# An attention hybrid: its convolution stage ordered by hand for each engine, with split weights and fewer fillers

### What does this kernel compute?

```
g, th, ph = conv1x1(x, Wg), conv1x1(x, Wt), conv1x1(x, Wp)      # 32 channels each, with biases
x = conv1x1(softmax(th^T ph) g, Wo) + x                          # "conv" attention, per batch
t = tokens(x)
t = t + causal_attention(layer_norm(t))                          # 4 heads of 16, W_attn, W_proj
t = t + mixture(layer_norm(t))                                   # 8 experts, 2 hidden layers, batch norm, relu
out = from_tokens(t)
```

### What does the change do?

- `pack_conv` is loaded in two transfers: the 256 columns of `th4` first, then the other 258 columns with a semaphore of their own. `pack_ident` follows as the third transfer on ACT's queue.
- Five load fillers in place of ten. The first projection has one filler between its halves and one behind them. The filler ahead of step 2 goes; that ahead of step 1 stays.
- The product `conv_g` by `conv_woT` moves behind the first projection on PE, and its copy behind the first `f_tmp` on ACT.
- Each engine gets a written list `front` for the steps ahead of slot 7; `schedule` gives the rest. On DVE the layer norm's statistics are a step of their own (3.05), and the remainders of batch 2 come ahead of the maximum of batch 1. Statistics and normalising of batch 3 come behind batch 1's queries and keys.
- The transposed scores go to `s1t` (A's third bank and Q[0] in turn), the products of step 3 to PR[1], M, Q[1] and M. The waits change with the banks.
- Steps 5 and 9 (values and output projection) are made on column halves: eight records in place of four.
- The residuals of batches 2 and 3 alternate.

The core of the diff:

```diff
-        FILL = {"loads": 10, 1: 1, 2: 1}
+        FILL = {"loads": 5, 0: 1, 1: 1}
+        pv1 = [... for bank in (PR[1], M, Q[1], M)]
+        s1t = [(A[:, 2, :], Q[0])[b % 2] for b in range(B)]
# ACT
-            act.dma_start(packs["conv"][:, :], a["pack_conv"]).then_inc(conv_in, 16)
+            act.dma_start(packs["conv"][:, 0:2 * P], a["pack_conv"][:, 0:2 * P]).then_inc(conv_in, 16)
+            act.dma_start(packs["conv"][:, 2 * P:], a["pack_conv"][:, 2 * P:]).then_inc(conv_vx_in, 16)
             act.dma_start(packs["ident"][:, :], a["pack_ident"]).then_inc(ident_in, 16)
-            act.wait_ge(vx_w, 1)
-            copy(conv_vx[:, 0:C], Q[1][0:C + 1, 0:C]).then_inc(vxw_ok, 1)
+            front = ((0, 0), (0.1, 0), (0, 1), (0.1, 1), (0, 2), (0.1, 2), (2, 0), (0, 3), (0.1, 3), (2, 1), (2, 2), (4, 0),
+                     (2, 3), (5.1, 0), (5.2, 0), (4, 1), (5.6, 0), (5, 0))
+                if step == 0.1:
+                    if b == 0:
+                        act.wait_ge(vx_w, 1)
+                        copy(conv_vx[:, 0:C], Q[1][0:C + 1, 0:C]).then_inc(vxw_ok, 1)
# DVE
+            front = ((0, 0), (1, 0), (0, 1), (0, 2), (1, 1), (1, 2), (2, 0), (0, 3), (3, 0), (3.05, 0), (1, 3), (3.1, 0),
+                     (3, 1), (3.05, 1), (3, 2), (3.1, 1), (5.1, 0), (3, 3), (3.05, 2))
# PE
+            front = ((0, 0), (0.1, 0), (0, 1), (0.1, 1), (1, 0), (0, 2), (0.1, 2), (2, 0), (1, 1), (2.1, 0), (1, 2), (0, 3),
+                     (0.1, 3), (2, 1), (3, 0), (1, 3), (2.1, 1), (2, 2), (2.1, 2), (3, 1), (2, 3), (3, 2), (4, 0), (2.1, 3),
+                     (5.1, 0), (3, 3), (5, 0), (4, 1), (5.5, 0))
                     for i in range(2):
                         last = mm(Q[b % 2][:, i * N:(i + 1) * N], conv_th4[:, i, :], x1[:, b, :])
+                        if b == 0 and i == 0:
+                            keep_busy(0, M[:, :])
                     last.then_inc(f_ps, 1)
+                    if b == 0:
+                        keep_busy(0, M[:, :])
+                    if b == 0:
+                        pe.wait_ge(conv_vx_in, 16)
+                        mm(Q[1][0:C + 1, 0:C], conv_g, conv_woT).then_inc(vx_w, 1)
                 if step == 2:
-                    pe.wait_ge(f_split, 2 * min(b + 2, B))
+                    pe.wait_ge(f_split, 2 * (3 if b == 1 else b + 1))
                 if step == 3:
-                    pe.wait_ge(m1_ok, min(b + 2, B))
+                    if b == 2:
+                        pe.wait_ge(f_split, 2 * B)
+                    if b == 3:
+                        pe.wait_ge(t1_ok, 2)
# steps 5 and 9, here step 9
-                        last = mm(Q[0][:, n * C:(n + 1) * C], yT[b][:, n * P:(n + 1) * P], attn_proj)
+                        for t in range(2):
+                            last = mm(Q[0][t * C:(t + 1) * C, n * C:(n + 1) * C],
+                                      yT[b][:, n * P + t * C:n * P + (t + 1) * C], attn_proj)
# the residuals of batches 2 and 3
-            for b in range(SB, B):
-                residual(b)
+            residual(SB, SB + 1)
```

More of the change, by code:

```diff
@@ L1 @@
 from contextlib import ExitStack
+import itertools
 import numpy as np
@@ L282, in slot_of @@
                 return FFN_SLOT[step] if b == 0 else None
[L283 to L288, removed]
+            if step in BATCH_OF:
+                return FRONT_SLOTS if b == BATCH_OF[step] else None
             if step in (10, 10.2) and (b == 2) != (step == 10.2):
@@ L292, in slot_of @@
                 return None
-            if step < CONV_STEPS:
-                return int(step) + b
             return ATTN_SLOT[step] + 2 * b
         def schedule(*order):
-            for slot in range(SLOTS):
+            for slot in range(FRONT_SLOTS, SLOTS):
                 for step in order:
@@ L363, in root @@
                                    ALU.pow).then_inc(ln[i]["s_pow"], 1)
-            for step, b in schedule(9, 6, 10, 10.2, 7, 0.9, 1, 3):
-                if step in (0.9, 1):
+            front = ((1, 0), (1, 1), (1, 2), (3, 0), (1, 3), (3, 1), (3, 2))
+            for step, b in itertools.chain(front, schedule(9, 6, 10, 10.2, 7, 3)):
+                if step == 1:
                     if b == 0:
@@ L417, in xT_copy @@
                 copy(out, bank[:, 0:N]).then_inc(ln[i]["s_TT"], 1)
-            for step, b in schedule(8, 10.2, 11.3, 0, 0.1, 2, 5.1, 5.2, 10, 8.2, 5, 11.0, 11.1, 5.6, 7, 11.2, 12.0, 12.2, 4):
+            front = ((0, 0), (0.1, 0), (0, 1), (0.1, 1), (0, 2), (0.1, 2), (2, 0), (0, 3), (0.1, 3), (2, 1), (2, 2), (4, 0),
+                     (2, 3), (5.1, 0), (5.2, 0), (4, 1), (5.6, 0), (5, 0))
+            for step, b in itertools.chain(front, schedule(8, 10.2, 11.3, 5.1, 5.2, 10, 8.2, 5, 11.0, 11.1, 7, 11.2, 12.0, 12.2, 4)):
                 if step == 0:
@@ L554, in normed @@
                                     ALU.subtract, ALU.mult).then_inc(l["s_xs"], 1)
-            for step, b in schedule(6, 8.1, 6.1, 6.2, 3.2, 0.9, 1, 3, 0, 5.1, 5.3, 3.1, 9, 12.1, 9.1, 12.3, 8, 7, 2):
+            front = ((0, 0), (1, 0), (0, 1), (0, 2), (1, 1), (1, 2), (2, 0), (0, 3), (3, 0), (3.05, 0), (1, 3), (3.1, 0),
+                     (3, 1), (3.05, 1), (3, 2), (3.1, 1), (5.1, 0), (3, 3), (3.05, 2))
+            for step, b in itertools.chain(front, schedule(6, 8.1, 6.1, 6.2, 3.1, 5.1, 5.3, 3.05, 3.15, 9, 12.1, 9.1, 12.3, 8,
+                                                           7)):
                 if step == 0:
@@ L577, in _ @@
                     i.then_inc(t1_ok, 1)
+                if step == 3.05:
                     layer_norm(0, b, t1[b], t1_ok)
-                if step in (3.1, 3.2):
+                if step in (3.1, 3.15):
                     normed(0, b, t1[b])
@@ L689, in transposed, with residual @@
                 last.then_inc(ln[i]["s_T"], 1)
-            def residual(b):
-                pe.wait_ge(t2_ok, b + 1)
+            def residual(*batches):
+                pe.wait_ge(t2_ok, batches[-1] + 1)
                 for n in range(NB):
-                    side = (b % SB) * C
-                    mm(sums[b // SB][side:side + C, n * P:(n + 1) * P], t2[b][:, n, :], ident, start=(n == 0),
-                       stop=False)
+                    for b in batches:
+                        side = (b % SB) * C
+                        mm(sums[b // SB][side:side + C, n * P:(n + 1) * P], t2[b][:, n, :], ident, start=(n == 0),
+                           stop=False)
             def first_layer(s, q):
@@ L723, in second_layer @@
                     last.then_inc(layer_ps[s], 1)
-            for step, b in schedule(8, 10.2, 6, 8.1, 8.15, 0.9, 3, 0, 0.1, 1, 2, 2.1, 5.1, 5, 10, 8.2, 8.25, 11.0, 7, 7.1, 5.5, 9,
-                                    11.2, 12.0, 12.2, 9.9, 4):
+            front = ((0, 0), (0.1, 0), (0, 1), (0.1, 1), (1, 0), (0, 2), (0.1, 2), (2, 0), (1, 1), (2.1, 0), (1, 2), (0, 3),
+                     (0.1, 3), (2, 1), (3, 0), (1, 3), (2.1, 1), (2, 2), (2.1, 2), (3, 1), (2, 3), (3, 2), (4, 0), (2.1, 3),
+                     (5.1, 0), (3, 3), (5, 0), (4, 1), (5.5, 0))
+            for step, b in itertools.chain(front, schedule(8, 10.2, 6, 8.1, 8.15, 5.1, 5, 10, 8.2, 8.25, 11.0, 7, 7.1, 9, 11.2,
+                                                           12.0, 12.2, 9.9, 4)):
                 if step == 0:
                     pe.wait_ge(x_in[min(b, 1)], 16)
+                    if b == 0:
+                        pe.wait_ge(conv_in, 16)
                     if b == 1:
@@ L746, in _ @@
                     last.then_inc(vx_ps, 1)
-                if step in (0.9, 1):
+                if step == 1:
                     if b > 1:
                         pe.wait_ge(m1_ok, b - 1)
-                    if b > 2:
-                        pe.wait_ge(t1_ok, b - 2)
                     if b == 0:
```

32 lines of the change are left out of this document (17 added, 15 removed).

### What did one profiled run look like?

The page is one execution under the profiler, slowest core; times in us unless marked ns, Lnnn a source line. Parts: engine busy times, 40 slices in busy tenths (PEclk is TensorE's granted clock), DMA queues, the critical chain, the costliest instruction groups (busy, mean ns, idle before and its releaser), DMA issues.

```text
span 76.0 us, 1446 instructions
## 1 busy us (share of the span) xinstructions
PE 66.5 (87%) x535; PEld 43.6 (57%) x535; DVE 47.9 (63%) x145; ACT 36.1 (47%) x74; POOL 15.9 (21%) x27
## 2 busy tenths in 40 slices
PE   3999984958896989999999999799959999999960
PEld 1328963946774774676667765457246274556520
DVE  2020668988589799089759955980551964799460
ACT  0604543072375067407640954249754458697500
POOL 3000033333320591041033203260312300000000
PEclk9999999999999999999999999999999999999999
DMA  0895000000000000000000000000000000000003
GB/s 5 238 301 237 0 0 0 0 0 0 9 0 4 0 0 0 0 9 0 0 0 0 0 0 9 0 0 4 0 0 0 0 0 9 0 0 0 0 34 103
DMA packets 961, 1.83 MB, mean 24 GB/s; under 512 B 120, under 2 KB 569, under 8 KB 955
## 3 DMA queue, kind: packets, MB, share of 16 engines
q1 hardware_dynamic: 732, 1.54, 6.2%
q10 hardware_dynamic: 222, 0.21, 1.1%
HBM read 1.48 MB, written 0.26 MB: 23 GB/s over the span
## 4 chain that ended last, share of the span: by engine, by line
PE 64%; DVE 13%; issue 8%; ACT 8%; POOL 3%; POOLq 0%; ACTq 0%
PE A L667 27%; PE M L667 15%; PE Q L667 10%; PE PR L667 8%; ACT p L456 4%; DVE m L599 3%; DVE m L595 3%; PE Q L687 2%; DVE m L565 2%; DVE th_s L495 2%; DVE ph_s L495 2%; POOL diag L307 1%; ACT h L412 1%; POOL ln_rs L362 1%; POOL xsum L392 1%
## 5 line engine op out<-in xcount | busy, mean ns | idle before, releaser
L307 POOL TENSOR_TENSOR diag<-neg_ident,m 128x256 fp32r<-128x256 f32 (+1 forms) x8 | 6.6, 826 | 21.6 <-DVE m L565 13.4
L362 POOL TENSOR_TENSOR ln_rs<-ln_var,half 128x2 f32<-128x2 f32 x8 | 5.6, 700 | 21.0 <-DVE ln_var L538 21.0
L412 ACT ACTIVATE h<-PR,bn_c,bn_s 128x256 f32<-128x256 f32 (+1 forms) x13 | 7.8, 637 | 2.1 <-PE PR L667 2.0
L402 ACT ACTIVATE qk_tmp<-PR 128x512 fp32r<-128x512 f32 x8 | 4.3, 594 | 7.5 <-PE PR L667 7.5
L456 ACT ACTIVATE p<-A 128x512 f32<-128x512 f32 (+1 forms) x8 | 6.0, 808 | 2.9 <-PE A L667 2.9
L552 DVE TENSOR_SCALAR ln_xs<-t,ln_mv,ln_rs 128x128 f32<-128x128 f32 x16 | 4.8, 343 | 3.3 <-POOL ln_rs L362 3.3
L667 PE MATMUL M<-warm 128*128 128x512 bf16 x10 | 4.4, 629 | 1.2 <-DVE warm L497 1.2
L667 PE MATMUL M<-p,v 128*32 128x256 f32 (+1 forms) x64 | 4.9, 333 | 0.4 <-ACT p L456 0.2
L599 DVE TENSOR_REDUCE m<-A 128x4 f32<-128x1024 f32 x4 | 4.9, 1214 | 0.0
L595 DVE TENSOR_REDUCE m<-A 128x4 f32<-128x512 f32 x4 | 2.8, 691 | 3.0 <-PE A L667 2.8
L402 ACT ACTIVATE f_tmp<-Q 128x512 fp32r<-128x512 f32 x4 | 2.4, 598 | 4.7 <-PE Q L667 4.7
(11 more groups left out here) (134 smaller groups left out, 138.8 us busy)
## 6 DMA issues: line engine op xcount, KB each, us to landing
pack_ffn<-in_pack_ffn_dram SPq DMA_DIRECT2D x1, 712.0 KB, 5.9
pack_attn<-in_pack_attn_dram SPq DMA_DIRECT2D x1, 276.0 KB, 3.9
out_dram<-o_sb SPq DMA_DIRECT2D x2, 128.0 KB, 1.7
x<-in_x_dram SPq DMA_DIRECT2D x1, 195.0 KB
pack_conv<-in_pack_conv_dram ACTq DMA_DIRECT2D x1, 130.5 KB
pack_ident<-in_pack_ident_dram ACTq DMA_DIRECT2D x1, 70.0 KB, 3.6
x<-in_x_dram SPq DMA_DIRECT2D x1, 65.0 KB
```

Of the source, the lines that this page charges most:

```text
L307: return engine.tensor_tensor(out, neg_ident[:, :].unsqueeze(1).to_broadcast([P, n, P]), m.unsqueeze(2).to_broadcast([P, n, P]), ALU.mult)
L362: pool.tensor_tensor(ln[i]["rs"][b][:, :], ln[i]["var"][b][:, :], half[:, 0:NB], ALU.pow).then_inc(ln[i]["s_pow"], 1)
L402: return act.activation(out, in_, ACT.Copy)
L412: act.activation(out, bank, ACT.Relu, bias=bn_c[:, i, q:q + 1], scale=bn_s[:, i, q:q + 1]).then_inc(relu_ok[s], 1)
```

### What were the times without the change?

| | us |
|---|---|
| median of 3 runs | 77.64 |
| lowest and highest | 77.51, 77.99 |
| the profiled execution, its own time | 77.84 |
| its span (first to last instruction) | 76.0 |
| PE busy | 66.5 (87%) |
| DVE busy | 47.9 (63%) |
| ACT busy | 36.1 (47%) |
| POOL busy | 15.9 (21%) |

### What was predicted before the run?

The prediction took the chain of PE, DVE and ACT hand-overs, set by the first 24 us, as the bound. 77.84 - 0 - 1.6 - 0.4 - 0.1 = 75.74, less 0.2 to the median: 75.5 us, range 74.4 to 76.9.

### What happened to the run time?

Run time went down by 3.4%.

| | us |
|---|---|
| median of the 4 executions first timed | 77.28 |
| all four | 74.96, 75.06, 79.51, 81.74 |
| kernel before, beside them | 77.51, 77.64, 77.99, 83.13 |
| ratio to the kernel before | 0.9664, 95% interval 0.9607 to 0.9721 |
| profiled execution, its span | 81.74, 79.9 |

The account below looks back on a forecast made before the run.

Parts of the forecast that it names:

- rival D: At the start and in the lists: data there when fillers end, records overlap more; 74.9 us, chance 0.15.
- Part 1: Start, split load and fillers: earlier `f_tmp` lost again to the weights' copy; gain 0, from +0.4 to -1.3 us.
- Part 2: Engine lists from 9.2 us on: step 5.1 comes earlier; gain 1.6 us, bounds 0.9 and 2.4.
- Part 3: Batch 3's statistics and normalising fit DVE's hole ahead of the attention's maximum of batch 1; cost 0, up to 0.5 us.
- Part 4: Column halves gain 0.4 us at projections of batches 2 and 3, bounds 0 and 0.9; alternating residuals 0.1.
- B: At the start: 2.4 GHz comes later, because PE pauses at 3.34 and for the weights' copy; 76.6 us, chance 0.15.
- C: In the front: low clock level lasts past 9.3 us, to about 12; 1.3 us slower, 78.9 us, chance 0.06.

Follow-up runs that it names:

- b1: The changed kernel timed again without an edit: 74.97 to 81.9 us, five of six executions late (78.4 us or more).
- d1: The changed kernel once more without an edit, to profile its start: 79.65, 81.06 and 75.38 us; the 79.65 was traced.
- b4: The changed kernel without the two fillers in and behind the first projection: 78.85 to 80.51 us, all six late, ratio 1.0217 to the kernel before.
- c1: The changed kernel with seven load fillers in place of five: 75.13 to 80.33 us, one of six late, ratio 0.9755 to the kernel before.
- c4: The changed kernel with ten load fillers, values and output projection on whole columns, residuals one after the other: 76.46 to 81.19 us.
- d4: The changed kernel with ten load fillers on 64 rows in place of five on 128: 81.68 to 83.73 us, all four late, ratio 1.0568.
- b3: The changed kernel with ten load fillers in place of five: 75.7 to 76.73 us, none of six late, ratio 0.9839 to the kernel before.
- d2: The changed kernel with nine load fillers and none in or behind the first projection: 75.41 to 80.45 us, four of six late.
- b2: The changed kernel, five load fillers, with values and output projection on whole columns, residuals one after the other: 75.83 to 82.18 us, five of six late.
- c2: The changed kernel with ten load fillers and the weights' product and copy first, as in the kernel before: 75.32 to 83.08 us, two late.
- c3: The changed kernel with ten load fillers and DVE's maximum of batch 1 ahead of batch 2's remainders: 77.94 to 78.56 us, ratio 1.0094.
- d3: The changed kernel with five float32 load fillers, 256 columns on 128 rows: 76.09 to 77.39 us, none of ten late, ratio 0.9897.

### Why was the prediction right, and where it was not?

**The number.** 75.5 was forecast; 75.03 follows from the ratio and lies in the range of 74.4 to 76.9, nearer to rival D's 74.9 than to the forecast. That holds for executions that reach 2.4 GHz in time. That two of the four first timed did so was luck: over all that were run, the changed kernel was late in 9 of 13 (four first timed, b1, d1). By its own signs the prediction failed in these, "above all if the low level lasts". The kernel before was late too: in 1 of 4 beside the first timing, 2 of 11 beside b1 to b4, 6 of 11 beside c1 to c4, 9 of 19 beside d1 to d4, in all 18 of 45, most of them with a fallen clock. The rates vary so much from chip to chip that they can't be given as constants of the kernels; b1 and the kernel before beside it (5 of 6 against 2 of 11) are the fairest pair.

The parts add up. From the spans (before 76.0; the good executions of the changed kernel 73.1 and 73.3; c1 74.0; b3 74.3; d2 73.6):

| | start (filler ahead of the scores) | start to 5.1 | scores to end |
|---|---|---|---|
| before | 8.55 | 11.96 | 49.35 |
| b3, ten fillers | 9.15 | 10.27 | 48.72 |
| c1, seven | 8.79 | 10.27 | 48.74 |
| d2, nine and none between | 8.40 | 10.28 | 48.77 |

**Part 1, the start: the term of the sum that was mis-sized.** I had 0, between +0.4 and -1.3. From 77.64 to 75.03 it is 2.61 us; the other two parts take 1.69 and 0.61 of it and leave 0.3 of gain for the start. Against the profiled execution of before, which lay 0.2 above the median, 2.9 us less of span leave 0.6. The first lies within my bounds, the second a little outside. That is worked out, not seen, since no good execution with five fillers was profiled, and its cause stays open. One candidate is that I let the projection run at 1.2 GHz up to 5.6: in b3 the level came ahead of 5.3, so it can come before the projection has ended. The other is the landing. PE waited for the first half of `pack_conv` until 3.92, 3.71 and 3.67 (after, b1, b2), which fits my 3.7, but in d1 and b4 it didn't wait at all (3.35, 3.38), which is rival D's case. Rival D's 2.9 us use figures that the Trainium skill, page "DMA: Bandwidth & Descriptors", section "Anatomy of one DMA", gives for transfers issued by GpSimd; these go out on ACT's queue, and three of five traces have the landing later.

That the copy's place loses what the early `f_tmp` wins was right: PE waits 0.3 us for it in after and b3, and in c2, at the same level, step 0.1 would start 0.3 us earlier. That the third place of `pack_ident` costs nothing was right in its trace (5.96) and in b3 and c3, where the first use of it came at 7.01 and 7.49, 2.0 and 2.5 us later than before and not the 0.8 that I had counted as covered. It was covered there because ten fillers hold the scores back to 9.1. In the thirteen traces of the new order the first use lies between 5.55 and 7.85. The scores follow it by 1.5 us at the least (b3: 7.01 to 8.35, and 0.14 until PE sees it); in a good execution of the changed kernel, whose scores I estimate near 8.1 (9.15 less 1.1), a landing after 6.6 would hold them up. No trace here shows such a case.

**Part 2, the lists: right in mechanism and size.** 1.69 against 1.6, and the points lie where I put them. Counted from the first maximum (DVE, here b3, with the first use of `pack_ident` and the hole of part 3):

```profile
7.01 0.23 DVE L503 TENSOR_SCALAR neg_ident<-pack_ident 128x128 f32<-128x128 f32 x1 [5.74 <-DMA pack_ident<-in_pack_ident_dram]
...
9.81 0.69 DVE L571 TENSOR_REDUCE m<-A 128x2 f32<-128x512 f32 x1 [1.46 <-PE A L674]
...
30.23 0.60 DVE L555 TENSOR_SCALAR ln_xs<-t,ln_mv,ln_rs 128x128 f32<-128x128 f32 x2 [0.81 <-POOL ln_rs L361]
...
31.53 0.69 DVE L602 TENSOR_REDUCE m<-A 128x4 f32<-128x512 f32 x1 [0.30 <-PE A L674]
```

The projection of batch 3 comes 2.83 us behind it (forecast 3.0), the transposes 8.64 (8.9), step 5.1 9.61 (9.8), the attention scores 13.22 (13.35). c3 shows that undoing the place of the remainders of batch 2 alone costs 1.16 of it.

**Part 3: right.** Statistics and normalising of batch 3 fit into DVE's hole, and 0.30 us of idle time are left ahead of the maximum at 31.53; I had 0.2.

**Part 4: right, a little small.** 0.61 against 0.5; only the projections of batches 2 and 3 count (0.21 for the one, about 0.34 for the other, where I had 0.2 each), the residuals give 0.05 instead of 0.1.

**The rivals.** B and C were one thing, and my chances for them were far too low: 0.15 and 0.06. "Against it stands that PE has more work without a pause after 6.9 than the fillers gave" is the sentence that failed. PE did have that work, up to 21.5 us and without a pause worth the name, and the level did not come. I had taken work for work. b3 against b1 (none of six late against five of six, same chip) shows that the number of load fillers matters, and d4 against d3 and b3 that their rows do. That the real work fails to bring the level because its first half is mostly products on 65 rows is argued from this, not shown: no run gave the projections 128 rows. The late traces agree with it. In five of the six the level rose in a stretch without any product on 65 rows (in the first trace it begins at 18.67), in d1 within a projection, right behind such a stretch. B's first reason, the pause at 3.34, isn't needed: d1 and b4 were late without it. C's price (1.3 us slower) was too small: 81.74 against 77.64, since the low level lasted to 21.9 us and not to 12. What decides between a good and a late execution of one and the same kernel was not settled, and neither was what the single fillers and the pause of 0.3 us for the copy do to the level.

No version here beats the changed kernel's best executions. Ten load fillers with the new lists (76.1, none of six late) beats the kernel before by 1.6% and gives up 1.1 us of the best case against 5 us of the worst. That none was late is no promise: on another chip, where the kernel before was late in six of 11, the two variants c2 and c4 with ten fillers were late in two of six and one of six. Seven fillers on that chip had a lower best and one late execution in six. The five float32 fillers (d3, none of ten late where the kernel before was late in nine of 19) are the best attested, and only 1% faster than the good executions of the kernel before.

### What carries over to other kernels?

Fillers bought a clock level here, and taking them out was a bet that the real work would buy it as well. Ask how many rows that work uses, and time enough executions to see both levels before a saving of half a microsecond is believed. When two traces are compared step by step, take the level's share off everything ahead of the step, the fillers too (c2). In lists written by hand, find the one entry that feeds the longest chain (here the remainders of batch 2) and put it ahead of the one that waits anyway. Small products on column halves pay only where the engine behind them waits for PE.

### What did the runs show of the hardware?

- Ten load fillers on 64 rows of the array left TensorE at 1.2 GHz in 4 of 4 executions (82 to 84 us); ten on 128 rows brought 2.4 GHz in 6 of 6 (b3), five in float32 on 128 rows in 10 of 10 (d3); one trace of each, the others by their times. In the changed kernel PE worked from 7.5 to 21.5 us, with the projections on 65 rows, at the lower level.
- A wait of 1.42 us in the middle of the front was followed by a fall of the level (granted clock 0.50 from 16 to 18 us) in c3; with waits of 0.25 and 0.39 there was none in the fronts of c1, c2, b3 and d2, and none in the kernel before, whose longest wait in the front is 0.96.
- The granted clock reads 1.00 in traces whose products take twice as long (the changed kernel's, up to 21.9 us). It showed the fall in c3, but not a level that had not come yet.
- Eight records on 64 by 64 tiles take 0.38 us where four on 64 by 128 take 0.58 (the output projection in b3 and in c4, both at 2.4 GHz).
- The transfer of `pack_ident`, issued third on its queue at 1.74 or 1.75 us, was first used at 5.55 to 7.85 us in thirteen executions.
